# Three chunk matmul groups moved to other places in TensorE's order, and x and w0 loaded tile by tile

## The edit

x and w0 lie in HBM without pairing and are loaded by single tiles of 256 KB, x then w0 for each k, each with its own semaphore; the second sample's x is still loaded in two transfers. In TensorE's order one chunk moves from behind the first four `mid_corr` to ahead of them, one from behind all `mid_corr` to between (4, 5) and (6, 7), and one from behind `out_corr` 4 and 5 to ahead of them.

```diff
-                sp.dma_start(xt[:, 0, PAIR * n:PAIR * (n + 1)], x[0, n]).then_inc(x0_in[n], 16)
-                sp.dma_start(w0_raw[:, PAIR * n:PAIR * (n + 1)], w0[n]).then_inc(w0_in[n], 16)
-            for n in range(NT // PAIR):
-                sp.dma_start(xt[:, 1, PAIR * n:PAIR * (n + 1)], x[1, n]).then_inc(x1st_in[n], 16)
+            for k in range(NT):
+                sp.dma_start(xt[:, 0, k, :], x[0, k * P:(k + 1) * P, :]).then_inc(x0_in[k], 16)
+                sp.dma_start(w0_raw[:, k, :], w0[k * P:(k + 1) * P, :]).then_inc(w0_in[k], 16)
+            for n in range(2):
+                sp.dma_start(xt[:, 1, 2 * n:2 * n + 2], tiles(x[1])[:, 2 * n:2 * n + 2]).then_inc(x1st_in[n], 16)
...
-            generate_next(2)
+            generate_next(3)
             for q in range(4):
                 mid_corr(*MID_ORDER[q])
-            generate_next(2)
+            generate_next(1)
             out_base_step(0)
             generate_next(2)
             out_base_step(1)
-            for q in range(4, NB * NT):
+            for q in (4, 5):
                 mid_corr(*MID_ORDER[q])
             generate_next(1)
+            for q in (6, 7):
+                mid_corr(*MID_ORDER[q])
             out_base_step(2)
...
             for n in range(NT):
                 out_corr(n)
-            generate_next(1)
+            generate_next(2)
             for n in range(NT, NT + NB):
                 out_corr(n)
-            generate_next(2)
+            generate_next(1)
             for n in range(NT + NB, NT * NB):
                 out_corr(n)
...
-                act.wait_ge(x0_in[k // PAIR], 16)
+                act.wait_ge(x0_in[k], 16)
                 xs_high(0, k)
-                act.wait_ge(w0_in[k // PAIR], 16)
+                act.wait_ge(w0_in[k], 16)
```

More of the change, by code:

```diff
@@ L35 @@
 FIRST_LOW, SECOND_LOW = 2, 3
-PAIR = 2
 CHUNK = 2048
@@ L182, in build @@
         vecs_in = sem("vecs_in"); cond_in = sem("cond_in"); bias1_in = sem("bias1_in"); bias2_in = sem("bias2_in")
-        w0_in = [sem(f"w0_in{n}") for n in range(NT // PAIR)]
-        x0_in = [sem(f"x0_in{n}") for n in range(NT // PAIR)]
+        w0_in = [sem(f"w0_in{n}") for n in range(NT)]
+        x0_in = [sem(f"x0_in{n}") for n in range(NT)]
         x1st_in = [sem(f"x1st_in{n}") for n in range(2)]; w1_in = sem("w1_in"); down_in = sem("down_in"); up_in = sem("up_in")
@@ L934, in channels @@
     return np.moveaxis(v.reshape(*v.shape[:-1], NT, P), (-1, -2), (0, 1)).reshape(P, -1)
-def by_pairs(v):
-    v = v.reshape(*v.shape[:-2], NT // PAIR, PAIR, P, v.shape[-1])
-    return np.ascontiguousarray(np.moveaxis(v, -3, -2))
 def kernel(x, cond_1024, L0_cond_weight, L1_cond_base_up, L1_cond_base_down, L1_cond_ln_gamma, L1_cond_ln_beta, L1_cond_W1,
@@ L951 @@
     shared = {
-        "w0": by_pairs(np.asarray(L0_cond_weight)),
+        "w0": np.ascontiguousarray(L0_cond_weight),
         "base_up_t": np.ascontiguousarray(np.asarray(L1_cond_base_up).T),
@@ L964 @@
         in_maps.append({
-            "x": by_pairs(x_t[own]),
+            "x": np.ascontiguousarray(x_t[own]),
             "cond": np.ascontiguousarray(cond[own]),
```

## The program it belongs to

```python
# layer 0: x [b, 512, 512], y = cond [b, 512]
ys  = y / sqrt(512)
d   = rsqrt(einsum('bi,io->bo', ys * ys, w0 * w0) + 1e-8)
x   = x + einsum('bsi,io->bso', x * ys[:, None], w0) * d[:, None]
# layer 1: base weights plus rank-8 factors made from cond
h   = gelu(layernorm(y) @ W1 + bias1)
a1, b1, a2, b2 = split(h @ W2 + bias2, 4)          # each [b, 512, 8]; W2 is 512 x 16384, 32 MB
mid = gelu(x @ base_down + (x @ a2) @ b2.T)
out = mid @ base_up.T + (mid @ b1) @ a1.T
return x + out
```

## Baseline

| | |
|---|---|
| median of 3 runs | 135.55 us (135.11 to 135.62) |
| profiled execution, its own time | 134.65 us |
| its span on the slowest core (core 1) | 132.9 us |
| spans of the eight cores | 130.1 to 132.9 us |
| busy: TensorE (PE), VectorE (DVE), ScalarE (ACT) | 90%, 76%, 30% of the span |
| read from HBM, written | 39.93 MB, 2.10 MB |
| TensorE's waits for `fac_rows` at `mid_corr` (L465) | 1.1 us, once |
| its wait for `mid` at `mid_corr` (L465) | 0.6 us, once |
| its waits for `fac_rows` at `out_corr` (L492) | 2.2 us, two times, longest 1.4 us |
| granted TensorE clock, 8 to 12 us | 0.50 of full |
| DMA share, 90 to 120 us | 0.98 to 1.01 |
| start of `out_base_step(0)`, `(1)`, `(2)` in the chain of work that ended last | 80.42, 85.22, 91.76 us |
| last matmuls of the last chunk end, by the chain | 127.8 us |

### Profiler output for the unedited kernel

One profiled execution on the slowest core, in us unless ns is written; L12 is line 12 of the kernel. 1 busy time (PEld: TensorE's weight loads), 2 busy tenths in 40 slices (PEclk: granted clock), 3 DMA queues, 4 the chain that ended last, 5 costly groups with the idle time before them and its releaser, 6 DMA issues.

```text
span 132.9 us, 2115 instructions; the slowest of 8 cores (130.1 to 132.9 us)
## 1 busy us (share of the span) xinstructions
PE 119.9 (90%) x799; PEld 82.7 (62%) x799; DVE 100.9 (76%) x252; ACT 40.1 (30%) x73; POOL 10.6 (8%) x20
## 2 busy tenths in 40 slices
PE   6619999999999999999999889989999999999560
PEld 6517858586848585858677456554855588756340
DVE  3079946994599999995462788979999999836842
ACT  1259941454800411112550048015750011000000
POOL 7887000000000000000000000000000000000000
PEclk9955899999999999999999999999999999999995
DMA  3899999999969999999999999999999999999964
GB/s 98 195 310 337 337 290 320 353 363 321 348 242 330 313 318 297 291 394 343 321 340 350 303 350 358 353 326 335 375 343 335 343 358 335 338 344 295 390 239 158
DMA packets 8703, 42.15 MB, mean 317 GB/s; under 512 B 979, under 2 KB 979, under 8 KB 4726
## 3 DMA queue, kind: packets, MB, share of 16 engines
q1 hardware_dynamic: 8496, 41.95, 93.3%
q10 hardware_dynamic: 198, 0.08, 0.3%
HBM read 39.93 MB, written 2.10 MB: 316 GB/s over the span
## 4 chain that ended last, share of the span: by engine, by line
PE 85%; DMA 6%; DVE 4%; issue 1%; ACT 0%; DVEq 0%; SPq 0%
PE ps L317 18%; PE ps L408 17%; PE ps L321 16%; PE ps L318 16%; DMA w_raw<-in_w 6%; PE ps L437 3%; PE ps L438 3%; PE ps L465 2%; DVE xt L797 2%; PE ps L398 2%; PE ps L352 2%; PE ps L416 1%; PE ps L355 1%; PE ps L492 1%; PE ps L358 1%
## 5 line engine op out<-in xcount | busy, mean ns | idle before, releaser
L317 PE MATMUL ps<-xs_hi,w_hi 128*128 128x512 f32 x60 | 25.1, 418 | 0.0
L753 DVE SCALAR_TENSOR_TENSOR products<-w_ring,h_rows 128x512 f32<-128x512 f32 x40 | 24.7, 682 | 0.0
L321 PE MATMUL ps<-xs_hi,w_lo 128*128 128x512 f32 x60 | 23.5, 391 | 0.0
L318 PE MATMUL ps<-xs_lo,w_hi 128*128 128x512 f32 x60 | 23.4, 390 | 0.0
L317 PEld LDWEIGHTS ps<-xs_hi,w_hi 128*128 128x128 f32 x60 | 11.2, 187 | 8.9 <-issue 5.3
L408 PE MATMUL ps<-w_ring,hidden 128*32 128x256 f32 (+2 forms) x232 | 16.5, 406 | 0.0
L317 PE MATMUL ps<-x_hi,down_hi 128*128 128x512 f32 x32 | 13.0, 407 | 0.0
L321 PEld LDWEIGHTS ps<-xs_hi,w_lo 128*128 128x128 f32 x60 | 11.3, 188 | 2.5
L318 PEld LDWEIGHTS ps<-xs_lo,w_hi 128*128 128x128 f32 x60 | 11.3, 188 | 2.2 <-issue 0.2
L321 PE MATMUL ps<-x_hi,down_lo 128*128 128x512 f32 x32 | 12.5, 391 | 0.0
L318 PE MATMUL ps<-x_lo,down_hi 128*128 128x512 f32 x32 | 12.5, 390 | 0.0
(11 more groups left out here) (118 smaller groups left out, 168.7 us busy)
## 6 DMA issues: line engine op xcount, KB each, us to landing
w_ring<-in_w SPq DMA_DIRECT2D x21, 1024.0 KB, 14.4
late_ring<-in_w SPq DMA_DIRECT2D x5, 1024.0 KB, 18.0
w_sb<-in_w SPq DMA_DIRECT2D x3, 1024.0 KB, 13.9
w_raw<-in_w SPq DMA_DIRECT2D x3, 1024.0 KB, 12.1
xt<-in_x SPq DMA_DIRECT2D x4, 512.0 KB, 9.8
out<-xt SPq DMA_DIRECT2D x8, 256.0 KB, 3.0
w_raw<-in_w SPq DMA_DIRECT2D x2, 512.0 KB, 8.7
w_raw<-in_base_down SPq DMA_DIRECT2D x1, 1024.0 KB, 10.6
```

Of the source, the lines that this page charges most:

```text
L317: pe.matmul(bank, w[0], m[0], start=start, stop=False)
L318: pe.matmul(bank, w[0], m[1], start=False, stop=False)
L321: return pe.matmul(bank, w[1], m[0], start=False, stop=stop)
L753: dve.scalar_tensor_tensor(out=products[:, summed[0] % NB], in0=homes[HOME[slot]][:, g * DIM:(g + 1) * DIM], scalar=1.0, in1=h_rows[:, b], ...
```

## Forecast, written ahead of the run

TensorE was taken to set the end, with the W2 stream close behind. Gains of 0.35 + 0 + 0.7 + 1.0, about 2.0 us, were cut to 1.2 us by the stream: 134.3 us, range 133.2 to 135.7.

## Measured

Slower: a run takes 7.6% more time than it did.

| | before | changed |
|---|---|---|
| median | 135.33 us (134.75 to 135.62, 4 runs) | 145.56 us (145.43 to 145.68, 4 runs) |
| ratio | | 1.076, 95% interval 1.0731 to 1.0789: slower |
| profiled execution, its span | 134.65 us, 132.9 us | 145.44 us, 143.7 us |
| mean granted TensorE clock of the eight cores | 0.964 to 0.996 | 0.820 to 0.827 |

A forecast was written before the change was run, and what follows sets the result against it.

The forecast's parts named there:

- the start gains 0.35 us: First layer's start: w0's copy starts near 8.4 us, not 8.78, as ys waits for the vectors until 7.05; gain 0.35 us.
- the whole sum: Gains of start, first corrections, second corrections and A1's second piece: 0.35 + 0 + 0.7 + 1.0, about 2.0 us.
- the chunk put ahead of the first corrections: First corrections of mid: it fills the 1.06 us wait, but the wait moves behind the corrections; gain 0.
- the chunk put between the second corrections: Second corrections: the third step can start when its tile is split, at 91.03 us, not 91.76; gain 0.7 us.
- the chunk put into the wait for A1's second piece: A1's second piece: the wait of 1.45 us takes a chunk of 1.1 us; gain 1.0 us.
- the W2 stream: Kernel's end: W2 all there only at about 125.8 us, last chunk's end not much before 126.2; 1.2 us left.
- the strongest way to slower: 2 KB pieces slow the first 3 MB, earlier stores delay W2's last quarter over 2 us: 136.0 us; slower by over 0.5%: 0.09.

## Review

### Why the prediction was wrong

The main cause of the outcome is the clock. From about 10.5 us to the end the changed kernel's TensorE ran at a granted 0.81 of full on all eight cores, where the kernel before ran at 1.00 from about 14 us on. The two long stretches of TensorE's work became 15.2 us longer by it, in spite of shorter waits; 4.75 us came back at the start. The loads by single tiles brought it: alone they took 147.7 us, with one to three pairs of neighbouring cores limited in each of 6 executions; the new order alone took 134.1 us, with none limited in 7.

Of what the loads changed at the start, the full clock weighs most in the counts. With 1 warm-up matmul in place of 12, the first products started as early but at half clock, and 1 of 32 pairs was limited. With the first products held back to about 9 us, and the clock fallen to half ahead of them or within 1.1 us behind, it was 0 of 32. With 28 warm-up matmuls they started as late, but at full clock, and it was 10 of 36. So the early start isn't needed, though with it and the full clock together it was 15 of 16. Nor is the full clock enough: the kernel before with 28 warm-up matmuls had 1 of 32. These counts come from different chips. What in the chip sets the limit, what in the loads by tile makes it likelier, and whether it answers to the operands' values wasn't settled.

Point by point:

- **That the start gains 0.35 us, because the first scaled x needs the vectors, and these land at 7.05 us.** Wrong, the first of two steps that failed. It took a landing time as fixed that other transfers set. With w0 and x in 256 KB pieces the vectors' small transfer landed by 3.8 us, the first product began at 6.01 and not 9.55 us, and as TensorE had been idle for 0.6 us only, it began at full clock: the second input tile's products began 4.75 us earlier, from 14.66 us on the slowest core before to 9.91 on the slowest core now. It was also read on one core: on four of the eight the vectors had landed before 5 us, on the other four after 6.6.
- **That the rest of the kernel would go on at the clock that the profile of before showed.** This was never said and carried the whole sum, and this is the step that turned the sign: the clock went to 0.81, for the 15.2 us above. The trace of before had a stretch at 0.50 on six of eight cores and pairs of neighbours 1.2 to 2.3 us out of step; the change took both away, and nothing in the prediction asked what TensorE's clock would do after a full-clock start on all eight.
- **That the chunk put ahead of the first corrections gives nothing, as the path from `fac_rows` to the first split tile is already as long.** Right. With the order alone the wait of 1.06 us ahead of them became one of 1.09 us behind them.
- **That the chunk put between the second corrections gives 0.7 us.** Right within 0.2 us: from the first of these corrections to the third step of the output's product took 3.76 us before (88.00 to 91.76), and 3.17 us with the order alone (88.92 to 92.09); a wait of 0.47 us is left.
- **That the chunk put into the wait for A1's second piece gives 1.0 us.** Right for the wait: the waits ahead of the output's corrections went from 2.2 us to 1.0 with the order alone. Not all of it reached the end: from the third step to the end of the last chunk took 36.0 us before (91.76 to 127.79) and 35.6 with the order alone (92.09 to 127.67), as the last chunk then waited for its transfer.
- **That the W2 stream, all landed at about 125.8 us, caps the sum at 1.2 us.** A cap is there. The order alone gained 1.0 us in the medians (ratio 0.9903) and met a wait of 0.4 us for the last transfer. The changed kernel with its first products held back, and the one with 1 warm-up matmul, waited 2.4 and 3.4 us for late chunks in traces with nothing limited, and took 136.1 and 135.6 us. When the changed kernel itself was run again and wasn't limited from the start, it took 136.0 us, with 2.8 us of such waits. But there the clock was at 0.81 from 39 to 62 us, and the kernel before took 139.1 us beside it, so the limit had a part in that time too.
- **That the strongest way to slower is small transfers and early stores that delay the last quarter of W2, so that TensorE waits for it and the time ends at 136.0 us.** It isn't what made 145.56 us: there the last chunks waited for no transfer at all, as TensorE was the slower of the two by then. But it is near what came where the limit stayed away: with the first products held back and with 1 warm-up matmul, TensorE waited 1.8 and 2.1 us for the last load and the kernels took 136.1 and 135.6 us, beside 135.1 and 135.4 us of the kernel before. With the order alone and the large transfers this wait was 0.4 us. That the small transfers or the stores are the reason wasn't tried by itself.

The level agrees with the 0.81 here, and the onset, 4.5 us behind the first products, is near. By that rule the kernel before should have been limited as well; in its 37 executions on the first two chips it wasn't in 35, with eight cores at work on matmuls for over 100 us. And with the loads alone changed, one pair of neighbours could be limited and the other pair of its die not (cores 6 and 7 at 145.8 and 145.6 us, 4 and 5 at 132.0 and 132.3). When the changed kernel was run again, four cores did fall together, within 0.6 us, but 33 us behind the first products, and the clock came back to 1.00 near 62 us with the matmuls going on. The measurement decides: dense work on all cores isn't enough here, the start matters.

### What to carry to other kernels

When a change makes TensorE start earlier or wait less at the start, look at the granted clock of all cores before anything else: here a clock of 0.82 on every core cost 10 us, and all the waits that the new order was after came to 3.9 us. Before filling idle time at the start, ask what it is protecting: loads that let the products start early at full clock brought the limit here, where the new order was worth about 1 us. And measure parts of a change apart, as the good half (the order, 0.9903) was hidden in a ratio of 1.076. When a count of limited cores decides, run both kernels side by side, as the same kernel took 145.56 us at one time and 135.96 at another.

### What the runs showed of the hardware

- The limit to 0.81 where it held for all or most of the span took pairs of neighbouring cores: 0 and 1, 2 and 3, 4 and 5, or 6 and 7, alone or several, and never one core of a pair, in the changed kernel and the altered ones and in the kernel before beside them. Limited cores took 143 to 150 us, the others in the same executions 129 to 136 us. The passing one, in the changed kernel run again, took cores 0 to 3 at 38.5 to 39.1 us and 4 to 7 at 46 to 47.
- Whether it comes varies from execution to execution and from time to time: loads by tile alone brought it on 12 of 24 pairs, the changed kernel on 15 of 16; when that was run again with the same start, none was limited before 38 us, and the clock was back at 1.00 near 62 us. Whether it varies from chip to chip isn't shown.
- Loading in pieces of 256 KB, from another layout, instead of 512 KB let a small transfer of another queue, issued at 0.73 us in both kernels, land by 3.8 us instead of 7.0 on the slowest core, and in the changed kernel the first products of neighbours lay 0.2 us apart at most, where they had been 1.2 to 2.3. That being in step brings the limit isn't shown: the changed kernel run again started as much in step (6.0 to 6.2 us on all eight cores) and wasn't limited from the start, and the one with 28 warm-up matmuls was limited on 10 of 36 pairs with first products 1.3 us apart in its trace.
